# Dense layers of a graph network: the last 21 of 98 target tiles summed from gathered rows instead of count products

## The edit

The count matrix is made and multiplied only for the first 154 of 196 target units (77 of 98 tiles): five full groups and two of the four banks of the sixth. The units from 154 on lose their counting steps in the edge stage on all engines. Every layer stores its new table to memory, group by group. GpSimd then gathers, for the edges of the last 43 edge groups (339 tiles of 128 edges per layer), one table row of 256 bytes per edge, into a ring of four buffers of eight tiles. VectorE makes one-hot matrices of the edges' targets within a window of 128 nodes, TensorE multiplies rows by one-hots, and VectorE adds the result to an accumulator `tail`. These sums stand between the chunks: four in group 0, eight in each of the groups 1 to 4, three in the half group 5, and four behind chunks 3 and 4 of the next layer. The outputs of groups 5 and 6 read `tail` and move into the next layer's first group. The copy that stages a group for its transpose moves from GpSimd to VectorE. The flag now skips whole blocks: the program for irregular graphs is a block of its own behind the regular one.

```diff
+FULL = 5
+MIXED_BANKS = 2
+DENSE_UNITS = (BANKS * FULL + MIXED_BANKS) * BU
+TAIL_FIRST = 153
+TAIL_GROUPS = EGROUPS - TAIL_FIRST
+TAIL_RING = 4
+FIRST_ADDS, ADDS, MIXED_ADDS, LATE_ADDS = 4, 8, 3, 4
...
-            with eng.Fori(1, STEPS - 1) as t:
+            with eng.Fori(1, DENSE_UNITS // 2) as t:
                 for q in range(2):
                     body(t, q)
+            with eng.Fori(DENSE_UNITS // 2, STEPS - 1) as t:
+                for q in range(2):
+                    body(t, q, counting=False)
...
+                def store(n, g):
+                    sp.wait_ge(S["input"], GROUPS * n + g + 1)
+                    sp.sem_inc(S["passed"], 1)
+                    to = G["tables"][n % 2].rearrange("(k p) d -> p k d", p=P)[:, bass.ds(g * GT, GT), :]
+                    sp.dma_start(to, table[n % 2][:, bass.ds(g * GT, GT), :]).then_inc(S[f"stored{n % 2}"], 16)
+                for n in range(LAYERS):
+                    for j in range(CHUNKS):
+                        load(n, 0, j)
+                        if n == 0 and j == SLOTS - 1:
+                            for g in range(GROUPS):
+                                store(0, g)
+                        if n and j == 7:
+                            store(n, GROUPS - 2)
+                        if n and j == 9:
+                            store(n, GROUPS - 1)
+                    with sp.Fori(1, FULL) as g:
+                        for j in range(CHUNKS):
+                            load(n, g, j)
+                            if j == 8 and n < LAYERS - 1:
+                                store(n + 1, g - 1)
...
+        @blk.gpsimd
+                for n in range(LAYERS):
+                    pool.wait_ge(S[f"stored{n % 2}"], 16 * GROUPS * (n // 2 + 1))
+                    for e in range(TAIL_GROUPS):
+                        s = e % TAIL_RING
+                        if e >= TAIL_RING:
+                            pool.wait_ge(S["used"], TAIL_GROUPS * n + e - TAIL_RING + 1)
...
+                        for i in range(tail_tiles(e)):
+                            at = e * ET + i
+                            pool.indirect_dma_start(got_rows[s][:, i, :], None, G["tables"][n % 2], bass.IndirectOffsetOnAxis(ap=T["tail_plan"][:, at:at + 1], axis=0)).then_inc(row_in[s], 16)
...
+                def place(n, e, buffer):
...
+                    nc.vector.tensor_tensor(hot[buffer][:, :, :], T["iota_w"][:, :].unsqueeze(1).to_broadcast([P, ET, W]), places, ALU.is_equal).then_inc(S["hot"], 1)
+                def add(n, e):
+                    base = dve.value_load(dst_seq[bass.ds(EG + (TAIL_FIRST + e) * EG, 1)].unsqueeze(0), min_val=TAIL_BASE, max_val=NP - 1)
+                    dve.wait_ge(S["added"], TAIL_GROUPS * n + e + 1)
+                    dve.wait_ge(S["used"], TAIL_GROUPS * n + e + 1)
+                    there = tail[:, bass.ds(base - TAIL_BASE, W)]
+                    nc.vector.tensor_tensor(there, there, ps_w, ALU.add).then_inc(S["added"], 1)
...
+                def add_up(n, e, slot, buffer, uses, tiles, out_of_bank):
+                    pe.wait_ge(row_in[slot], 16 * uses)
+                    pe.wait_ge(S["hot"], TAIL_GROUPS * n + e + 1)
+                    pe.wait_ge(S["added"], TAIL_GROUPS * n + e + 1)
...
+                    for i in range(tiles):
+                        last = mm(ps_w, got_rows[slot][:, i, :], hot[buffer][:, i, :], start=(i == 0), stop=(i == tiles - 1))
+                    last.then_inc(S["used"], 1)
...
+                for n in range(LAYERS):
+                    for j in range(CHUNKS):
+                        chunk(n, 0, j, True)
+                        if n and j == 0:
+                            begin_output(n - 1, FULL)
...
+                        if n and j == 2:
+                            transpose_input(n - 1, GROUPS - 1)
+                        if n and j in (3, 4):
+                            for i in range(LATE_ADDS // 2):
+                                tail_sum(n - 1, LATE_AT + LATE_ADDS // 2 * (j - 3) + i, GROUPS - 1)
+                        if n and j == 5:
+                            begin_output(n - 1, GROUPS - 1)
...
+                        if j >= CHUNKS - FIRST_ADDS:
+                            tail_sum(n, j - (CHUNKS - FIRST_ADDS), 0)
```

More of the change, by code:

```diff
@@ L641, in regular, with body @@
                 load_windows(0, bases)
-                def body(t, q, first=False, last=False):
+                def body(t, q, first=False, last=False, counting=True):
                     g = 2 * t + q
@@ L725, in regular, with body @@
                     take_u(0, 0, h)
-                def body(t, q, first=False, last=False):
+                def body(t, q, first=False, last=False, counting=True):
                     g = 2 * t + q
                     nt, nq = (t, 1) if q == 0 else (t + 1, 0)
-                    empty(t, q, 0)
-                    empty(t, q, 1)
+                    empty(t, q, 0, counting)
+                    empty(t, q, 1, counting)
                     if not first:
@@ L855, in regular, with count @@
                 pe.wait_ge(S["init"], 1)
-                def count(t, q, n):
+                def count(t, q, n, counting):
+                    if not counting:
+                        return
                     g = 2 * t + q
@@ L943, in body @@
                         if k % 2 == 0:
-                            count(t, q, k // 2)
+                            count(t, q, k // 2, counting)
                     if not last:
@@ L947, in body @@
                     spread(t, q, 1)
-                    count(t, q, 2)
+                    count(t, q, 2, counting)
                     if not last:
@@ L952, in body @@
                         turn(g - 1, 1 - q, 0)
-                    count(t, q, 3)
+                    count(t, q, 3, counting)
                     if not first:
                         turn(g - 1, 1 - q, 1)
-                    count(t, q, 4)
+                    count(t, q, 4, counting)
                     if not last:
@@ new lines, in dense @@
+        tmp, hb = (sb(n, [P, GT, D], F32) for n in ("tmp", "hb"))
+        small = sb("small", [P, 4, GT], F32)
+        inv1, inv2, t98 = (sb(n, [P, TILES], F32) for n in ("inv1", "inv2", "t98"))
+        WHL = [sb(f"WHL{i}", [P, D], F32) for i in range(3)]
+        WT = [sb(f"WT{i}", [P, D], F32) for i in range(3)]
+        IHL, G1HL, G1T = (sb(n, [P, D], F32) for n in ("IHL", "G1HL", "G1T"))
+        g1b, eps1 = sb("g1b", [D, 1], F32), sb("eps1", [P, 1], F32)
+        G2 = sb("G2", [D + 1, D], F32)
@@ new lines, in dense @@
+        ps_a = c.enter_context(nc.psum_tensor("ps_a", [P, BANKS, 512], F32))
+        ps_t = c.enter_context(nc.psum_tensor("ps_t", [P, 4, 512], F32))
+        ps_w = ps_t[:, 3, 256:256 + W]
+        S = G["signals"]
+        a_in = [sem(f"d_a_in{i}") for i in range(SLOTS)]
+        row_in = [sem(f"d_row_in{i}") for i in range(TAIL_RING)]
+        half = GT // 2
+        cols = [512, 512, 512, GC - 3 * 512]
+        wide = [P, GT, D]
+        PER = len(PARTS) * (BANKS * FULL + MIXED_BANKS)
+        AGGS = BANKS * FULL + MIXED_BANKS
@@ new lines, in dense, with only_if_regular, hot_of, banks_of @@
+        slot_tiles = [sum(tail_tiles(e) for e in range(s, TAIL_GROUPS, TAIL_RING)) for s in range(TAIL_RING)]
+        blk = c.enter_context(nc.Block())
+        def only_if_regular(eng, program):
+            flag = eng.value_load(G["irregular"], min_val=0, max_val=1)
+            with eng.If(flag < 1):
+                program(eng)
+        def hot_of(n, e):
+            return (TAIL_GROUPS * n + e) % 2
+        def banks_of(g):
+            return MIXED_BANKS if isinstance(g, int) and g == FULL else BANKS
@@ L1218, in dense, with dense_general @@
+def dense_general(nc, T, w, out, G):
+    with ExitStack() as c:
+        sb = lambda n, s, d: c.enter_context(nc.sbuf_tensor("g_" + n, s, d))
+        sem = lambda n: c.enter_context(nc.semaphore(n))
+        x_sb, ident, deg = T["x"], T["ident"], T["deg"]
+        h = sb("h", [P, TILES, D], F32)
+        table = [sb(f"table{i}", [P, TILES, 2 * D], F16) for i in range(2)]
+        hot = [sb(f"hot_g{i}", [P, GC], F16)[:, :] for i in range(XT)]
         agg = sb("agg", [P, GC], F32)
@@ L1229, in dense @@
         G2 = sb("G2", [D + 1, D], F32)
[L1230 to L1233, removed]
+        ps_a = c.enter_context(nc.psum_tensor("g_ps_a", [P, BANKS, 512], F32))
+        ps_t = c.enter_context(nc.psum_tensor("g_ps_t", [P, 4, 512], F32))
+        S = G["signals"]
         ends = sb("ends_d", [P, 2, XT], I32)
@@ L1247, in dense, with only_if_irregular @@
         blk = c.enter_context(nc.Block())
+        def only_if_irregular(eng, program):
+            flag = eng.value_load(G["irregular"], min_val=0, max_val=1)
+            with eng.If(flag > 0):
+                program(eng)
         @blk.sync
         def _(sp):
[L1251 to L1278, removed]
@@ L1495, in _ @@
+            only_if_irregular(dve, general)
         @blk.tensor
         def _(pe):
```

(42 more changed lines are left out.)

882 lines of the change are left out of this document (639 added, 243 removed).

## What the kernel has to compute

```python
h = jnp.maximum(_layernorm(x, axis=-1), 0.0)
x = x + _L0_gnn_ref(h, src, dst, edge_attr_8, ...)        # edge network, segment_sum over dst
h = jnp.maximum(_layernorm(x, axis=-1), 0.0)
for W in (W1, W2, W3):                                     # GCN
    agg = segment_sum((h * dis[:, None])[src], dst)        # dis = rsqrt(deg + 1)
    h = relu(((agg + h) * dis[:, None]) @ W.T)
x = x + h
e = jnp.maximum(_layernorm(x, axis=-1), 0.0); out = e      # light
for _ in range(3):
    e = segment_sum(norm[:, None] * e[src], dst); out = out + e
x = x + out / 4
h = jnp.maximum(_layernorm(x, axis=-1), 0.0)               # GIN
agg = segment_sum(h[src], dst)
x = x + relu(((1 + eps) * h + agg) @ W1.T + b1) @ W2.T + b2
```

## The kernel as it stood

| what | value |
|---|---|
| median of 3 runs | 6960.47 us (6947.46 to 6967.98) |
| profiled execution, its own time | 6952.35 us |
| profiled execution, span | 6950.7 us |
| granted TensorE clock, mean of the core | 0.98 |
| busy: PE / PEld / DVE / ACT / POOL | 94% / 49% / 42% / 22% / 28% |
| HBM read / written | 1297.90 MB / 180.36 MB |

### One profiled run, no edit

The page is one execution under the profiler, slowest core; times in us unless marked ns, Lnnn a source line. Parts: engine busy times, 40 slices in busy tenths (PEclk is TensorE's granted clock), DMA queues, the critical chain, the costliest instruction groups (busy, mean ns, idle before and its releaser), DMA issues.

```text
span 6950.7 us, 121710 instructions
## 1 busy us (share of the span) xinstructions
PE 6502.4 (94%) x37036; PEld 3436.7 (49%) x37036; DVE 2901.1 (42%) x5086; ACT 1513.5 (22%) x2894; POOL 1928.0 (28%) x1651
## 2 busy tenths in 40 slices
PE   1599999999999999789999999999999999999998
PEld 1344444444444444445555555555555555555554
DVE  6589999999999999540000001111000000111000
ACT  3444444444444444200000000000000000000000
POOL 4177777777777777200000000000000000000000
PEclk9699999999999999789999999999999999999999
DMA  4244444444444444267777777778888888888776
GB/s 161 80 130 132 130 133 130 132 129 130 131 129 132 130 132 130 81 239 276 276 279 271 269 272 278 277 275 290 287 291 294 293 287 292 293 293 282 263 264 224
DMA packets 752005, 1479.81 MB, mean 213 GB/s; under 512 B 111458, under 2 KB 142882, under 8 KB 751394
## 3 DMA queue, kind: packets, MB, share of 16 engines
q1 hardware_dynamic: 698704, 1370.07, 57.0%
q0 software_dynamic: 52096, 108.11, 5.5%
q10 hardware_dynamic: 1106, 0.26, 0.0%
HBM read 1297.90 MB, written 180.36 MB: 213 GB/s over the span
## 4 chain that ended last, share of the span: by engine, by line
PE 57%; DVE 1%; SPq 0%; issue 0%; DMA 0%; DVEq 0%; ACT 0%
PE ps_a L1524 52%; PE ps_t L1568 1%; PE ps_t L1570 1%; PE ps_t L1567 1%; PE ps_t L1536 1%; PE ps_t L1551 0%; PE ps_t L1572 0%; PE ps_t L1552 0%; SPq L1254 0%; DVE xc L106 0%; DVE h L111 0%; DVE sq L118 0%; DVE tmp L1392 0%; DVE sq L107 0%; DVE small L108 0%
## 5 line engine op out<-in xcount | busy, mean ns | idle before, releaser
L1524 PE MATMUL ps_a<-ring,table 128*128 128x448 fp8e4 x19208 | 3655.3, 353 | 43.7 <-DVE table L119 43.7
L1524 PEld LDWEIGHTS ps_a<-ring,table 128*128 128x128 f16 x19208 | 1881.5, 98 | 1793.6 <-DVE table L119 45.1
L679 POOL DMA_INDIRECT gathered<-u_source,plan x1568 | 1827.3, 1165 | 855.3 <-issue 574.9
L1322 POOL COPY hst<-h 128x896 f32 x28 | 26.9, 962 | 3917.6 <-PE ps_t L1536 2463.6
L707 ACT CAST unit<-ps_c 128x490 uint16<-128x490 f32 x1176 | 672.2, 572 | 1076.6 <-PE ps_c L867 1071.7
L905 PE MATMUL ps_m<-x_sb,M_sb 128*64 128x512 f32 x2352 | 799.8, 611 | 36.9 <-issue 36.5
L809 DVE TENSOR_TENSOR x_sb<-ps_b,u 128x1024 f32<-128x1024 f32 x588 | 690.4, 1215 | 144.5 <-PE ps_b L894 144.5
L1348 ACT ACTIVATE agg<-ps_a 128x448 f32<-128x448 f32 x196 | 106.5, 543 | 2912.0 <-PE ps_a L1524 2912.0
L798 DVE TENSOR_SCALAR cell_hot<-iota_n,cell,worth 128x246 f16<-128x246 f16 x2548 | 712.2, 363 | 0.0
L867 PE MATMUL ps_c<-cell_hot,lane_hot 128*128 128x246 f16 x2548 | 575.4, 268 | 84.9 <-ACT unit L707 65.2
L1469 DVE TENSOR_TENSOR hb<-ps_t,inv 128x448 f32<-128x448 f32 x42 | 26.2, 625 | 1449.0 <-PE ps_t L1570 1449.0
(11 more groups left out here) (212 smaller groups left out, 3730.5 us busy)
## 6 DMA issues: line engine op xcount, KB each, us to landing
ring<-counts SPq DMA_DIRECT2D x392, 1792.0 KB, 6.9
ring<-counts SPq DMA_DIRECT2D x196, 1904.0 KB, 7.2
counts<-unit SPq DMA_DIRECT2D x196, 784.0 KB, 3.7
dst_all<-targets_in_ring SPq DMA_DIRECT2D x197, 256.0 KB
gathered<-u_source,plan POOLq DMA_INDIRECT x1568, 3.2
window<-u_target SPq DMA_DIRECT2D x394, 32.0 KB
shared<-in_basisT SPq DMA_DIRECT2D x4, 1584.0 KB, 9.2
u_source<-shared SPq DMA_DIRECT2D x7, 896.0 KB
```

Source lines behind the costliest of these rows:

```text
L679: pool.indirect_dma_start(gathered[q][:, i, :], None, Us, bass.IndirectOffsetOnAxis(ap=T["plan"][:, at:at + 1], axis=0)).then_inc(S[f"rows ...
L1524: last = mm(ps_a[:, b, 0:BC].rearrange("p (u c) -> p u c", u=BU), table[n % 2][:, k, :], cells, start=(k == 0), stop=(k == TILES - 1))
```

## On the chip

Change in run time: -6.8%.

The changed kernel takes 6487.67 us (6474.67 to 6497.47, 4 runs) where the kernel before takes 6964.23 us beside it: 0.9319 of the time, 95% interval 0.9296 to 0.9342, so about 475 us or 6.8% less. The forecast was 6515 us.

A forecast was written before the change was run, and what follows sets the result against it. TensorE was taken as the limit in both stages before the change, then level with GpSimd's gather ring in dense layers, with gathers binding uncounted edge units. 6960 - 440 - 70 + 5 = 6455, plus 60 for DMA: 6515 us, range 6400 to 6680.

The forecast's parts named there:

- the dense stage: Seven layers after the edge work: fewer large count products, more small ones; about 3990 us falls to 3550, 440 us less.
- The edge stage: 42 units lose their counting; GpSimd's eight gathers at 1.44 us then bind a unit: 60 to 135 us saved, likely 70.
- allowance for DMA contention: 60 us added to the sum because DMA engines, already seven to eight tenths busy in dense layers, must carry small rows too.
- The layer's length: Dense layers: TensorE alone about 486 us (GCN) or 460 (light), level with gathers and store; about 500 us per layer taken.
- The loop: Per dense layer, GpSimd's gathers of 395 to 487 us and about 30 us behind the last: 425 to 517 us.
- The turn: Between dense layers, behind the last gather: its sum, a chunk, the output, VectorE's finish and the store, about 30 us.
- Waits at the first sums: At each dense layer's first sums of gathered rows, some 20 us of waiting.
- The start and the end of the dense layers: 40 us extra for first tables holding up the fourth chunk and for the last layer's late sums.
- The other side: Dense layers: a gather takes 2 us beside count loads, a layer 710 us, the kernel about 7900 us; slower had chance 0.08.

## Afterwards

### Why the forecast of 6515 us held, and which of its terms were off

**The main cause.** The kernel became 0.9319 of its time because TensorE has fewer large products to do: 4116 of 19208 count products of 190 ns are gone from the seven dense layers, against 2373 small ones that add 187.1 us. Of the nearly 600 us of difference the dense stage gained 374 us (4049.6 to 3675.1): TensorE now waits 139.7 us for gathered rows and 37.2 us for a count chunk, which it didn't before. The edge stage adds 104 us, from 42 units that are no longer counted: with the counting put back alone, the kernel took 6592 us.

**How far the number was luck.** The forecast without its allowance for DMA contention was 6455 us, 33 us below the measured 6488. It had the dense stage gain 66 us too much (440 forecast, 374 measured) and the edge stage 34 us too little (70 against 104). The 60 us added for contention, which no run shows, covered this, so 6515 us is nearer than its reasons are.

**The layer's length: right, with its two parts.** The forecast put TensorE's work at 486 and 460 us a layer (GCN and light), and beside it a loop of 425 to 517 us: GpSimd's gathers, then the turn, which is the way from the last gather through its sum, the output and the store to the next layer's first gather. It took 500. With one gather in place of eight, where TensorE hardly waits, layers took 484 (GCN) and 453 us (light). In the changed kernel they took 509 and 484 us. With TensorE's small products cut to an eighth the time didn't move (0.9317), so TensorE's work alone doesn't set a layer. The loop does: 339 gathers at 0.99 + 0.30 = 1.29 us are about 437 us (434 in the GCN layer shown), in a GCN layer GpSimd waits 18 us for TensorE to free one of its four buffers, and the turn is 57 us, 509 together. A light layer is 441 us and a turn of 43. Taking a layer's first sums from four to two, with no work removed, brought 60 us: TensorE is held up less there, comes to the last sums sooner, and the turn falls to 38 us (GCN) and 34 us (light), the layers to 494 and 474 us.

**The turn: mis-sized.** About 30 us stood for the last sum, a chunk, the output, VectorE and the store. It measured 57 us in GCN and 42 to 44 us in light layers. The forecast left out where the last sums stand: GpSimd was done at 3429.3 us, and TensorE, in its fixed order, came to those rows at 3458.7. It also left out the 18 us of waits for a buffer. The gathers themselves measured 434 to 441 us, near the middle of the 395 to 487 us forecast, so the loop of 509 us still lay inside the range of 425 to 517 us. The five layers in the middle took 496 us in the mean between their last table writes, and the 500 us taken held. Before, the same five took 555 us, where the forecast had 565, so each gained 58 us and not 65.

**Waits at the first sums: right in size.** Forecast 20 us a layer; TensorE waited 139.7 us for rows in seven layers. Not in the sum was what follows: here the granted clock is low for a while behind a wait. Granted clock by stretches of 10 us around one of those waits:

```profile
3480.00:3490.00 10.00, 10.00 (x60) 5.91 (x59) 2.91 (x3) 1.81 (x4) 2.70 (x3) 1.00 1.08 372
3490.00:3500.00 10.00, 1.79 (x14) 1.18 (x13) 0.00 (x0) 0.54 (x1) 7.56 (x9) 0.74 0.70 224
3500.00:3510.00 10.00, 10.00 (x48) 4.88 (x46) 2.10 (x4) 0.54 (x1) 7.56 (x9) 0.75 0.14 29
3510.00:3520.00 10.00, 5.16 (x28) 2.45 (x25) 0.74 (x1) 0.54 (x1) 7.56 (x9) 0.93 0.96 320
```

The columns are the stretch, its length, busy us and count of PE, PE's weight loads, VectorE, ScalarE and GpSimd, then the granted clock, the DMA share and GB/s. TensorE stood 8.2 us, the granted clock fell from 1.00 to 0.74 (a mix of the levels 2.4 and 1.2 GHz), and the chunk behind the wait took 8.71 us instead of 6.22. With one gather instead of eight the 14990 products behind the first 2940 us took 2901.8 us, in the changed kernel 2932.3: 30 us, which I put down to the low clock behind the waits.

**The start and the end of the dense layers: mis-sized.** The forecast gave 40 us to the stores that hold up the fourth chunk and to the late sums of the last layer together. The first alone was a wait of 37.2 us, and spreading the stores over later loads gave back 42 us. Behind the last count product the changed kernel still ran 61.7 us, the kernel before 28.5, so the second was 33 us. These 30 us, with the 7 us of each middle layer, make up nearly all of the 66 us.

**DMA contention, 60 us allowed: not found.** The DMA share in the dense layers rose from 0.79 to 0.83 to 0.86, and yet the median gather took 0.945 us, as in the edge stage. After layer 0's fourth chunk no product waited for a count chunk. Cutting seven of eight gathers saved about 9 us beyond the waits for rows, against the kernel whose gathers don't wait for the store, inside the uncertainty. What made gathers longer was again VectorE: of the 277 that took over 1 us, 194 had started while it made the one-hots of the sums from two SBUF tensors. The 277 cost GpSimd 111 us over a free gather, 16 us a layer.

**The edge stage: mis-sized.** Forecast 70 us, measured 104 (2.5 us a unit instead of 1.7). The step priced eight gathers at 1.44 us with their gaps, taken while VectorE was also making one-hots for the counts. Without those the price fell to 1.31 us (259 gathers in 340 us), so a unit is 10.5 us and not 11.5. The price of a gather hung on VectorE: when the wide one-hot of 1.88 us was left running for the same 42 units, with nobody reading it, gathers went back to 1158 ns and 49 us of the gain were lost; with the thirteen small f16 ones left running, 1056 ns and 19 us. In the timeline a gather that starts while VectorE compares two tensors in SBUF ends 0.8 us after that operation, up to 2.07 us instead of 0.94; one that has been under way for 0.37 us or more when the compare starts is not held up (294 of each kind in 1900 us of the kernel before). The Trainium skill has this under "SBUF — State Buffer", section "Who interferes with whom": a VectorE instruction with two SBUF inputs contends with a GpSimd instruction that reads SBUF. The trace agrees: held up beside both compares, not beside the multiply that reads PSUM. The same section lists `tensor_scalar` among the operations that can block GpSimd. The trace agrees in part: of 108 gathers that met small f16 `tensor_scalar` one-hots alone between 2400 and 2740 us, 92 took under 1 us and 16 took 1.00 to 1.52 us; no run here settles what sets those 16 apart. The rest of the rise of 45 ns in the mean comes from more gathers that started during `to_node` (32 instead of 20).

**The other side** (a gather at 2 us beside the count loads, 7900 us) didn't come about: the mean stayed at 0.99 us.

**A version that beats both.** Two sums in the first group, layer 0's stores spread out and the turn one chunk earlier took 6361.33 us, 0.9138 (0.9125 to 0.915) of the kernel before. TensorE still waits 78.2 us for rows there, with layers of 492 and 472 us against its own 484 and 453.

### What to carry to other kernels

When work is moved to an idle engine whose input is the result of the last step, write down its loop as a whole: its own stream, its waits for a free buffer, then the way from its last item through everybody's program order to its first item of the next step, and compare that with the busy engine's work. If the two are level, place the first uses late and the last uses early before removing any work; here that gave 60 us for no work, while removing seven eighths of the small products gave nothing. An instruction's price is read at the neighbours it will have, not at those it has now.

### What the runs showed that was not expected

- A wait of 6 to 8 us on TensorE costs about 2 us more in the chunk behind it (8.71 and 7.88 against 6.22 us), at a granted clock of 0.73 to 0.75 in stretches of 10 us.
- An indirect gather of 128 rows costs GpSimd 0.94 us alone, and up to 2.07 us when it starts during a VectorE compare of two SBUF tensors (2.83 us at most with the wide one-hot left running); a gather that is under way for 0.37 us or more by then isn't held up.
- Products show 193.2 ns of busy time each in the kernel with one gather even where the granted clock is 1.00 (1825 in 352.52 us), against 190 before. Most of this is the way of counting: from start to start the median is 189 ns in the kernel before and in the changed one, but at each of the 301 sums the last large product (it ends at 3508.66 us) still runs when the first small one starts (3508.49), so about 0.17 us counts for both, or some 3 ns per product.
- The opening part of the program took 309.7 to 324.9 us from kernel to kernel with the same instructions.
